# Rounding by writing 16-bit integers instead of adding and subtracting a large constant, in a cross-attention and mixture-of-experts kernel

## The chip, the cores and the metric

The kernel runs on one core of one Trainium2 chip. The metric is the device time of one execution in microseconds (us). Engines are named as in the profile: PE is TensorE, DVE VectorE, ACT ScalarE, POOL GpSimd and SP SyncE, which here only issues DMAs.

## The reference

2,048 tokens of width 256 go through a cross-attention to 512 keys with 16 heads of 16 channels, and then through eight experts, of which each token uses one. Queries and keys are rounded to whole multiples of a step per head and row, values per channel, probabilities to 0..255, the inputs of both feed-forward products per row, and the expert weights to -1, 0 or 1.

```
def _fq_sym(x, axis):                       # queries, keys, values
    s = jnp.maximum(jnp.max(jnp.abs(x), axis=axis, keepdims=True) / 127.0, 1e-08)
    return jnp.clip(jnp.round(x / s), -127.0, 127.0) * s
def _weight_quant(w):
    s = 1.0 / jnp.clip(jnp.mean(jnp.abs(w)), EPS, None)
    return jnp.clip(jnp.round(w * s), -1.0, 1.0) / s
def _act_quant(x):                          # inputs of both feed-forward products
    s = 127.0 / jnp.clip(jnp.max(jnp.abs(x), axis=-1, keepdims=True), EPS, None)
    return jnp.clip(jnp.round(x * s), -128.0, 127.0) / s
...
x = x + attention(layernorm(x), ctx)        # q, k, v by _fq_sym, softmax to 0..255
for e in range(8):                          # idx = argmax of the router's logits
    g, u = bitlinear(xf, wg[e]), bitlinear(xf, wu[e])
    y = bitlinear(jnp.square(jax.nn.relu(g)) * u, wd[e])
    out = out + jnp.where((idx == e)[:, None], y, 0.0)
```

## The kernel before

**Tiles and stages.** The tokens are cut into 16 tiles of 128. `run` writes out tiles 0 to 3, loops over tiles 4 to 11 in turns of four, and writes out 12 to 15. In a tile's turn t each engine works through eight units u, one for each pair of heads, and between them it does a slice of four other tiles: queries of t+1 and the first norm of t+2, projection and second norm of t-1 (`back1`), routing and gate/up product of t-2 (`ffn1`), hidden rounding of t-3 (`ffn2`), and down product of t-4 (`ffn3`). Every engine has its own queue in program order, written out by hand in `tile_work`; semaphores join them.

**The ring of a unit.** PE writes a pair's scores (L1355) into one of two PSUM buffers, DVE takes the maxima (`maxima`, L898), POOL makes the exponent's bias in two small instructions (`bias`, L692 and L696), ACT takes two exponentials (`exps`, L560), and PE may then write the scores of the pair after next into that buffer. The probabilities are transposed by DMAs that SP issues, for the product with the values (L1373).

**Rounding.** `MAGIC` is 1.5 x 2^23: an fp32 number to which it is added loses its fraction. POOL's `rounded` does it for both feed-forward inputs in two passes over 128x256: multiply by the inverse step and add (L668, into `a_m` or `h_m`), subtract (L673, into bf16 `a_q` or `h_q`). SP transposes the result by DMA (`turn_input`, `turn_hidden`) into `aT` or `hT`, and DVE multiplies it by the expert masks (`by_expert`, L1153, 64 times in all). In the last tile PE transposes `h_q` instead (L1580) and ACT copies it (L642). DVE scales a tile's queries into `q_s` (L882) and `query_rounded` (L889) adds and subtracts while it writes three copies into `q_rep`, which PE transposes.

**Set-up.** Before tile 0, DVE rounds the keys in two halves (`key_scaled` L945, `key_rounded` L950, then a split into three bf16 parts up to `key_part_2` L980) and the values (L1023, L1027), while ACT takes the sums of absolute weights (`weights_abs`, L499) and copies the turned keys out of PSUM (L588). All are in the queues' written order.

**Weights.** From unit 6 of tile 0 on, for 12 units, POOL scales two of the 24 weight matrices in each unit (`weights_scaled`, L765). One unit later ACT makes one of them ternary with Sign (L568), and DVE the other in two instructions, subtract and min (L1065), then max (L1069).

Of the kernel before, what the change touches and what calls it, by code (L numbers as in the profile page):

```python
# [1620 lines left out]
```

## Time and profile before

| | us |
|---|---|
| median of three runs | 390.46 |
| the three runs | 387.13, 390.46, 392.05 |
| the profiled execution | 387.19 |
| its span in the trace | 385.4 |

The span is what the trace covers of the profiled execution; some 1.8 us lie around it. All times of rows are from this one execution, and its own time is at the low end of the three runs.

### The profile page before, as it was taken

The numbers are of one execution on the slowest core, as the hardware profiler recorded it, in microseconds if no ns is written. First come the engines' busy times: TensorE is split into PE (matmuls) and PEld (weight loads), VectorE is DVE, ScalarE is ACT, GpSimd is POOL, SyncE is SP. The second block draws the span as 40 slices with busy tenths as digits, with TensorE's granted clock in tenths as the row PEclk, the third lists the DMA queues.
The fourth block names the chain that finished last, engine by engine and source line by source line (L and its number), as shares of the span: only waits on it lengthen the run. The fifth ranks groups of instructions, "written<-read, shape, count | busy, mean of one in ns | idle before, by whom it ended". The sixth has DMA issues, their size and how long they took to land.

```text
span 385.4 us, 9043 instructions
## 1 busy us (share of the span) xinstructions
PE 323.4 (84%) x2466; PEld 183.4 (48%) x2482; DVE 326.7 (85%) x720; ACT 294.5 (76%) x710; POOL 184.6 (48%) x537
## 2 busy tenths in 40 slices
PE   1955798879999989999989999899999898985953
PEld 0552244344545555555455555455555454544632
DVE  5797989998978999898987899989999989883641
ACT  1498698979888889888888788988888988883220
POOL 7331458864434545454544454545464635442322
PEclk9975556559588999898998899989899989897998
DMA  8973567546776968667876657675877786863000
GB/s 250 371 293 57 110 125 116 107 96 118 142 113 120 137 131 151 131 121 147 138 137 136 126 111 152 132 153 115 133 147 134 150 132 106 157 131 68 20 22 27
DMA packets 155746, 50.72 MB, mean 132 GB/s; under 512 B 146429, under 2 KB 153085, under 8 KB 155710
## 3 DMA queue, kind: packets, MB, share of 16 engines
q1 hardware_dynamic: 152990, 43.22, 59.4%
q10 hardware_dynamic: 2720, 7.08, 5.0%
q8 instruction: 15, 0.25, 0.3%
q14 instruction: 21, 0.17, 0.2%
HBM read 12.33 MB, written 2.10 MB: 37 GB/s over the span
## 4 chain that ended last, share of the span: by engine, by line
DVE 25%; PE 23%; ACT 20%; issue 19%; POOL 5%; DMA 4%; ACTq 2%; SPq 1%; DVEq 1%; POOLq 1%
ACT probs L560 13%; DVE s_max L898 12%; PE scores L1355 5%; PE front L1329 3%; POOL nb L696 3%; PE ffn L1478 2%; PE back L1445 2%; ACT w_scratch L499 2%; POOL nb L692 2%; DMA probsT<-probs 2%; PE ffn L1433 2%; DMA wkv_sb<-in_wkv 2%; PE heads_out L1373 2%; PE back L1462 2%; ACTq L490 2%
## 5 line engine op out<-in xcount | busy, mean ns | idle before, releaser
L560 ACT ACTIVATE probs<-scores,nb,q_scale 128x512 uint8<-128x512 f32 x256 | 196.9, 779 | 44.6 <-POOL nb L696 44.1
L898 DVE TENSOR_REDUCE s_max<-scores 128x2 f32<-128x1024 f32 x128 | 155.2, 1213 | 21.7 <-PE scores L1355 20.5
L1355 PE MATMUL scores<-kT,qT 48*128 48x512 bf16 x256 | 87.4, 437 | 22.3 <-ACT probs L560 17.9
L692 POOL TENSOR_TENSOR nb<-s_max,q_nscale 128x2 f32<-128x2 f32 x128 | 33.5, 262 | 136.0 <-DVE s_max L898 122.8
L1355 PEld LDWEIGHTS scores<-kT,qT 48*128 48x128 bf16 x256 | 20.2, 94 | 80.9 <-ACT probs L560 57.9
L1433 PE MATMUL ffn<-gu_w,am 128*128 128x512 bf16 x210 | 54.8, 382 | 1.1 <-issue 0.4
L1373 PEld LDWEIGHTS heads_out<-V,probsT 128*128 128x128 f16 x1024 | 37.6, 98 | 33.9 <-issue 25.1
L560 ACT ACTIVATION_READ_ACCUMULATOR probs<-scores,nb,q_scale 128x1 f32 x256 | 51.4, 201 | 0.0
L1373 PE MATMUL heads_out<-V,probsT 128*128 128x16 f16 x1024 | 46.4, 172 | 3.1 <-DMA probsT<-probs 3.1
L696 POOL TENSOR_TENSOR nb<-nb,ln_levels 128x2 f32<-128x2 f32 x128 | 40.6, 317 | 10.0
L1478 PE MATMUL ffn<-dn_w,hm 128*128 128x256 bf16 x256 | 39.9, 309 | 3.0 <-DVE hm L1153 3.0
L1478 PEld LDWEIGHTS ffn<-dn_w,hm 128*128 128x128 bf16 x256 | 27.1, 111 | 12.2 <-issue 5.5
L1433 PEld LDWEIGHTS ffn<-gu_w,am 128*128 128x128 bf16 x224 | 19.6, 99 | 19.7 <-issue 4.9
L1329 PE MATMUL front<-wq_sb,lnT 128*128 128x256 f32 x64 | 26.6, 513 | 0.0
L1153 DVE TENSOR_TENSOR hm<-maskT,hT 128x1024 bf16<-128x1024 bf16 x32 | 21.6, 682 | 5.7 <-issue 3.5
L1153 DVE TENSOR_TENSOR am<-maskT,aT 128x1024 bf16<-128x1024 bf16 x32 | 21.8, 682 | 3.9 <-ACT maskT L504 3.9
L1445 PE MATMUL back<-wp_sb,attnT 128*128 128x256 f32 x64 | 20.8, 458 | 0.0
L662 POOL TENSOR_TENSOR rstd<-var,minus_half 128x1 f32<-128x1 f32 x32 | 17.8, 556 | 2.5
L765 POOL TENSOR_SCALAR w_raw<-w_raw,w_inv 128x512 f32<-128x512 f32 x24 | 17.5, 740 | 0.0
L504 ACT ACTIVATE qT<-front 128x1024 bf16<-128x1024 bf16 x16 | 16.3, 1019 | 0.9 <-PE front L1339 0.9
L504 ACT ACTIVATE lnT<-front 128x256 f32<-128x256 f32 x16 | 6.3, 392 | 11.2 <-issue 11.2
L1316 PE MATMUL back<-rT,lnT 128*128 128x8 f32 x64 | 10.1, 266 | 5.4 <-ACT lnT L504 5.3
(168 smaller groups left out, 518.3 us busy)
## 6 DMA issues: line engine op xcount, KB each, us to landing
w_raw<-in_w_experts ACTq DMA_DIRECT2D x8, 768.0 KB, 10.1
x_ln<-in_x SPq DMA_DIRECT2D x16, 128.0 KB, 2.3
x_res<-in_x SPq DMA_DIRECT2D x16, 128.0 KB, 2.5
probsT<-probs SPq DMA_TRANSPOSE x128, 3.1
out_x<-y SPq DMA_DIRECT2D x16, 128.0 KB, 1.8
ctxT<-in_ctx_t ACTq DMA_DIRECT2D x1, 512.0 KB, 5.1
wkv_sb<-in_wkv SPq DMA_DIRECT2D x1, 512.0 KB, 6.6
bias_row<-in_biases SPq DMA_DIRECT2D x1, 260.0 KB
```

What stands on the lines that cost most here:

```text
L504: nc.scalar.activation(to, bank, func).then_inc(done.sem, 1)
L560: nc.scalar.activation(low[:, j, :, 0], scores[i][:, j, :], ACT.Exp, bias=nb[:, i, j:j + 1], scale=q_scale[:, parity(t), hd:hd + 1], accum ...
L692: nc.gpsimd.tensor_tensor(nb0[:, i, :], s_max[:, i, :], q_nscale[:, parity(t), 2 * pair:2 * pair + 2], ALU.mult) \
L696: nc.gpsimd.tensor_tensor(nb[:, i, :], nb0[:, i, :], ln_levels[:, :], ALU.add) \
L898: nc.vector.tensor_reduce(s_max[:, pair % 2, :], scores[pair % 2][:, :, :], axis=AX.X, op=ALU.max) \
L1153: nc.vector.tensor_tensor(to[:, c, :, :], maskT[:, parity(t), :, :], src[:, c, :].unsqueeze(1).broadcast_to([P, EXPERTS, P]), ALU.mult).th ...
L1329: ins = nc.tensor.matmul(front[:, 0:D], lnT1[:, c, :], wq_sb[:, c, :], start=False, stop=(c == DC - 1))
L1355: last = nc.tensor.matmul(scores[pair % 2][:, j, :], qT[r, parity(t), pair, :], kT[r, pair, :], start=True, stop=True)
L1373: last = nc.tensor.matmul(heads_out[:, hd * HD:(hd + 1) * HD], probsT[:, pair % RING, j * KC + k, :], V[:, k, hd * HD:(hd + 1) * HD], star ...
L1433: last = nc.tensor.matmul(gate_bank(t), am[:, c, e, :], gu_w[:, c, e, :, :].rearrange("p a n -> p (a n)"), start=(i == 0), stop=(i == DC * ...
L1445: nc.tensor.matmul(back[:, 0:D], attnT[:, c, :], wp_sb[:, c, :], start=False, stop=False)
L1478: last = nc.tensor.matmul(ffn[:, 0:D], hm[:, c, e, :], dn_w[:, c, e, :], start=(i == 0), stop=(i == DC * EXPERTS - 1))
```

## The change

Where a rounded number was made by adding and subtracting `MAGIC`, the product is now written to a tile of int16, and the write rounds. The int16 numbers are then read as they are: by DVE's mask product (`aT` and `hT` are int16, the masks and the result bf16), by the DMA transposes, by `key_value`, by copies into `q_rep` and `v_i`, and by ACT's Sign. POOL writes the scaled weights, with a min of 1, into the place of the bf16 weights (`gu_w`, `dn_w`), and DVE and ACT finish them there in place. For the last tile POOL gets one more copy, from int16 `h_q` to bf16 `h_last`, which PE transposes.

```diff
-        k_i = sb("k_i", [P, KC, D], fp32)
+        k_i = sb("k_i", [P, KC, D], i16)
-        v_s = sb("v_s", [P, DC, KEYS], fp32)
+        v_s = sb("v_s", [P, DC, KEYS], i16)
-        q_s = sb("q_s", [P, D], fp32)
+        q_s = sb("q_s", [P, D], i16)
-        a_m = sb("a_m", [P, D], fp32)
-        a_q = sb("a_q", [P, D], bf16)
-        aT = sb("aT", [P, DC, P], bf16)
+        a_q = sb("a_q", [P, D], i16)
+        aT = sb("aT", [P, DC, P], i16)
...
+        def rounded_weights(n):
+            return made(n).bitcast(i16)
...
-                    nc.scalar.activation(made(i), raw(i), ACT.Sign, bias=minus_magic[:, :]).then_inc(w_ready_act, 1)
+                    nc.scalar.activation(made(i), rounded_weights(i), ACT.Sign).then_inc(w_ready_act, 1)
...
-            def rounded(t, x, x_ready, nth, inverse, m, m_done, q, q_read, q_done):
+            def rounded(t, x, x_ready, nth, inverse, q, q_read, q_done):
                 after(pool, x_ready, t, nth)
-                carry(pool, "pool")
-                nc.gpsimd.tensor_scalar(m[:, :], x[:, :], inverse[:, :], MAGIC, ALU.mult, ALU.add) \
-                    .then_inc(m_done.sem, 1)
-                after(pool, m_done, t)
                 after(pool, q_read, shift(t, -1))
                 carry(pool, "pool")
-                nc.gpsimd.tensor_scalar(q[:, :], m[:, :], -MAGIC, 1.0, ALU.add, ALU.mult).then_inc(q_done.sem, 1)
+                nc.gpsimd.tensor_scalar(q[:, :], x[:, :], inverse[:, :], 1.0, ALU.mult, ALU.mult).then_inc(q_done.sem, 1)
...
-                nc.gpsimd.tensor_scalar(raw(n), raw(n), w_inv[:, m, e:e + 1], MAGIC, ALU.mult, ALU.add) \
+                nc.gpsimd.tensor_scalar(rounded_weights(n), raw(n), w_inv[:, m, e:e + 1], 1.0, ALU.mult, ALU.min) \
                     .then_inc(w_scaled, 1)
...
             hidden_rounded(LAST)
+            after(pool, h_q_done, LAST)
+            nc.gpsimd.tensor_copy(h_last[:, :], h_q[:, :]).then_inc(h_last_done, 1)
...
-                nc.vector.tensor_scalar(q_rep[:, :, 0:PARTS, :],
-                                        by_head(q_s[:, :]).unsqueeze(2).broadcast_to([P, HEADS, PARTS, HD]),
-                                        MAGIC, MAGIC, ALU.add, ALU.subtract).then_inc(q_rep_done.sem, 1)
+                nc.vector.tensor_copy(q_rep[:, :, 0:PARTS, :],
+                                      by_head(q_s[:, :]).unsqueeze(2).broadcast_to([P, HEADS, PARTS, HD])) \
+                    .then_inc(q_rep_done.sem, 1)
...
-            def key_scaled(i):
+            def key_rounded(i):
                 dve.wait_ge(k_chain[i], 3)
-                nc.vector.tensor_tensor(heads_of(k_s, i), heads_of(k_psum_v, i), spread(k_inv, i), ALU.mult) \
+                nc.vector.tensor_tensor(heads_of(k_i, i), heads_of(k_psum_v, i), spread(k_inv, i), ALU.mult) \
                     .then_inc(k_chain[i], 1)
-            def key_rounded(i):
-                dve.wait_ge(k_chain[i], 4)
-                nc.vector.tensor_scalar(k_i[:, half(i), :], k_s[:, half(i), :], MAGIC, MAGIC,
-                                        ALU.add, ALU.subtract).then_inc(k_chain[i], 1)
...
-                nc.vector.tensor_scalar(v_i[:, c, :], v_s[:, c, :], MAGIC, 0.0, ALU.subtract, ALU.add) \
-                    .then_inc(v_int_ready, 1)
+                nc.vector.tensor_copy(v_i[:, c, :], v_s[:, c, :]).then_inc(v_int_ready, 1)
...
                 for i in range(n, n + W_EACH, 2):
                     dve.wait_ge(w_scaled, i + 1)
-                    nc.vector.tensor_scalar(made(i), raw(i), MAGIC, 1.0, ALU.subtract, ALU.min) \
-                        .then_inc(w_clipped, 1)
-                for i in range(n, n + W_EACH, 2):
-                    dve.wait_ge(w_clipped, i // 2 + 1)
-                    nc.vector.tensor_scalar(made(i), made(i), -1.0, 1.0, ALU.max, ALU.mult).then_inc(w_ready, 1)
+                    nc.vector.tensor_scalar(made(i), rounded_weights(i), -1.0, 1.0, ALU.max, ALU.mult) \
+                        .then_inc(w_ready, 1)
```

`h_m`, `h_q` and `hT` are changed as `a_m`, `a_q` and `aT` are, and `hidden` now waits for `h_q_done` of the tile before in place of `h_m_done`. Three places in the queues show what moves. DVE in units 6 and 7 of tile 0, where it finishes two weight matrices, before and after:

```order
86 L898 TENSOR_REDUCE s_max<-scores 128x2
87 L1065 TENSOR_SCALAR gu_w<-w_raw 128x2x256
88 L1069 TENSOR_SCALAR gu_w<-gu_w 128x2x256
89 L898 TENSOR_REDUCE s_max<-scores 128x2
90 L852 BN_STATS bn<-x_ln 128x6
91 L1065 TENSOR_SCALAR dn_w<-w_raw 128x2x256
92 L1069 TENSOR_SCALAR dn_w<-dn_w 128x2x256
93 L898 TENSOR_REDUCE s_max<-scores 128x2
```
```order
83 L893 TENSOR_REDUCE s_max<-scores 128x2
84 L1052 TENSOR_SCALAR gu_w<-gu_w 128x2x256
85 L893 TENSOR_REDUCE s_max<-scores 128x2
86 L847 BN_STATS bn<-x_ln 128x6
87 L1052 TENSOR_SCALAR dn_w<-dn_w 128x2x256
88 L893 TENSOR_REDUCE s_max<-scores 128x2
```
The instruction L1065 is gone at each of its twelve places, and the one left (L1069 before, L1052 after) still stands behind the unit's other DVE work and ahead of the next maxima.

POOL in the last tiles, from `input_rounded` of the last tile to its last result, before and after:

```order
457 L668 TENSOR_SCALAR a_m<-ln,a_inv 128x256
458 L673 TENSOR_SCALAR a_q<-a_m 128x256
459 L735 TENSOR_TENSOR c<-a_step 128x1
460 L668 TENSOR_SCALAR h_m<-h,h_mul 128x256
461 L673 TENSOR_SCALAR h_q<-h_m 128x256
462 L751 TENSOR_TENSOR y_scale<-h_abs,sel 128x1
463 L740 TENSOR_TENSOR c<-a_step,sel 128x1
464 L743 TENSOR_TENSOR h_scale<-c 128x1
465 L758 TENSOR_TENSOR y<-y_part,x 128x256
466 L668 TENSOR_SCALAR h_m<-h,h_mul 128x256
467 L673 TENSOR_SCALAR h_q<-h_m 128x256
468 L751 TENSOR_TENSOR y_scale<-h_abs,sel 128x1
469 L758 TENSOR_TENSOR y<-y_part,x 128x256 x2
```
```order
444 L667 TENSOR_SCALAR a_q<-ln,a_inv 128x256
445 L729 TENSOR_TENSOR c<-a_step 128x1
446 L667 TENSOR_SCALAR h_q<-h,h_mul 128x256
447 L745 TENSOR_TENSOR y_scale<-h_abs,sel 128x1
448 L734 TENSOR_TENSOR c<-a_step,sel 128x1
449 L737 TENSOR_TENSOR h_scale<-c 128x1
450 L752 TENSOR_TENSOR y<-y_part,x 128x256
451 L667 TENSOR_SCALAR h_q<-h,h_mul 128x256
452 L813 CAST h_last<-h_q 128x256
453 L745 TENSOR_TENSOR y_scale<-h_abs,sel 128x1
454 L752 TENSOR_TENSOR y<-y_part,x 128x256 x2
```
Each rounding is one instruction instead of two, but behind the last one stands the new copy into `h_last`, so that two passes are left there.

DVE in the set-up, from the first half's scaled keys to the second half's, before and after:

```order
28 L945 TENSOR_TENSOR k_s<-scores,k_inv 128x512
29 L931 TENSOR_REDUCE k_max<-scores 128x32
30 L950 TENSOR_SCALAR k_i<-k_s 128x512
31 L936 TENSOR_SCALAR k_step<-k_max 128x32
32 L955 TENSOR_TENSOR k_q<-k_i,k_step 128x512
33 L941 RECIPROCAL k_inv<-k_step 128x32
34 L960 CAST k_rep<-k_q 128x32x16
35 L945 TENSOR_TENSOR k_s<-scores,k_inv 128x512
36 L964 TENSOR_TENSOR k_r<-k_q,k_rep 128x512
37 L950 TENSOR_SCALAR k_i<-k_s 128x512
```
```order
27 L940 TENSOR_TENSOR k_i<-scores,k_inv 128x512
28 L926 TENSOR_REDUCE k_max<-scores 128x32
29 L931 TENSOR_SCALAR k_step<-k_max 128x32
30 L945 TENSOR_TENSOR k_q<-k_i,k_step 128x512
31 L936 RECIPROCAL k_inv<-k_step 128x32
32 L950 CAST k_rep<-k_q 128x32x16
33 L940 TENSOR_TENSOR k_i<-scores,k_inv 128x512
```
The two instructions L950 are gone; the rest of the keys' chain keeps its order.

## Rows read from the trace of the kernel before

**Rows 1.** Page, part 1: busy us, share of the span, instructions.

```profile
PE 323.4 (84%) x2466; PEld 183.4 (48%) x2482; DVE 326.7 (85%) x720; ACT 294.5 (76%) x710; POOL 184.6 (48%) x537
```
**Rows 2.** Busy time in stretches: length, PE, PEld, DVE, ACT, POOL, PEclk, DMA share, GB/s.

```profile
52.00:90.00 38.00, 32.22 (x205) 16.52 (x206) 36.34 (x73) 32.30 (x75) 29.75 (x65) 0.57 0.60 107
90.00:320.00 230.00, 211.71 (x1749) 119.95 (x1757) 208.66 (x459) 196.43 (x484) 111.25 (x362) 0.92 0.72 134
```
**Rows 3.** Waits: who waited for whom, us in total, times, longest.

```profile
POOL nb L692 <- DVE s_max L898: 122.8, 102, 8.0
...
POOL a_q L673 <- POOL a_m L668: 3.6, 16, 0.3
```
**Rows 4.** Groups, the weights: out<-in, shapes, xcount, busy us, mean ns, idle before.

```profile
L765 POOL TENSOR_SCALAR w_raw<-w_raw,w_inv 128x512 f32<-128x512 f32 x24 | 17.5, 740 | 0.0
...
L568 ACT ACTIVATE gu_w<-w_raw,minus_magic 128x512 bf16<-128x512 f32 x8 | 5.8, 722 | 0.0
...
L1065 DVE TENSOR_SCALAR gu_w<-w_raw 128x512 bf16<-128x512 f32 x8 | 4.0, 494 | 0.0
...
L1069 DVE TENSOR_SCALAR gu_w<-gu_w 128x512 bf16<-128x512 bf16 x8 | 3.5, 439 | 0.3
...
L1065 DVE TENSOR_SCALAR dn_w<-w_raw 128x512 bf16<-128x512 f32 x4 | 2.4, 607 | 0.0
```
**Rows 5.** Timeline of DVE, two maxima of tile 1: start us, us.

```profile
70.97 1.21 DVE L898 TENSOR_REDUCE s_max<-scores 128x2 f32<-128x1024 f32 x1
...
77.70 1.21 DVE L898 TENSOR_REDUCE s_max<-scores 128x2 f32<-128x1024 f32 x1
```
**Rows 6.** Timeline of PE, the scores that these two maxima read.

```profile
69.56 1.28 PE L1355 MATMUL scores<-kT,qT 48*128 48x512 bf16 x2 [0.16 <-ACT probs L560]
...
75.61 0.61 PE L1355 MATMUL scores<-kT,qT 48*128 48x512 bf16 x2
```
**Rows 7.** Groups: maxima, roundings and their nearest neighbours in size or type.

```profile
L898 DVE TENSOR_REDUCE s_max<-scores 128x2 f32<-128x1024 f32 x128 | 155.2, 1213 | 21.7 <-PE scores L1355 20.5 <-issue 0.3
...
L889 DVE TENSOR_SCALAR q_rep<-q_s 128x768 bf16<-128x768 f32 x16 | 8.8, 549 | 0.0
...
L668 POOL TENSOR_SCALAR a_m<-ln,a_inv 128x256 f32<-128x256 f32 x16 | 8.5, 531 | 5.8 <-DVE a_inv L1113 5.8
...
L673 POOL TENSOR_SCALAR a_q<-a_m 128x256 bf16<-128x256 f32 x16 | 6.5, 404 | 3.6 <-POOL a_m L668 3.6
...
L950 DVE TENSOR_SCALAR k_i<-k_s 128x512 f32<-128x512 f32 x2 | 2.6, 1292 | 0.0
...
L955 DVE TENSOR_TENSOR k_q<-k_i,k_step 128x512 f32<-128x512 f32 x2 | 1.4, 682 | 0.0
...
L1027 DVE TENSOR_SCALAR v_i<-v_s 128x512 f16<-128x512 f32 x2 | 0.8, 420 | 0.0
...
L724 POOL TENSOR_TENSOR V_half<-V 128x512 f16<-128x512 f16 x1 | 1.2, 1152 | 0.0
```
**Rows 8.** Timeline of DVE, the maxima after a tile's query rounding in the loop.

```profile
208.37 1.23 DVE L898 TENSOR_REDUCE s_max<-scores 128x2 f32<-128x1024 f32 x1 [1.85 <-PE scores L1355]
```
**Rows 9.** Timeline of ACT in the set-up: the first copy of turned keys.

```profile
24.42 1.02 ACT L588 ACTIVATE kT<-back 128x1024 bf16<-128x1024 bf16 x1
```
**Rows 10.** Timeline of DVE in the set-up: the last instruction of the keys' first half.

```profile
22.55 0.41 DVE L980 CAST k_rep<-k_s 128x512 bf16<-128x512 f32 x1
```
**Rows 11.** Timeline of DVE in the last 15 us.

```profile
372.52 1.29 DVE L1153 TENSOR_TENSOR hm<-maskT,hT 128x1024 bf16<-128x1024 bf16 x2 [3.48 <-issue]
373.73 0.41 DVE L1161 TENSOR_TENSOR h<-g_square,scores 128x256 f32<-128x256 f32 x1
```
**Rows 12.** Timeline of ACT in the last 15 us.

```profile
372.25 0.42 ACT L542 ACTIVATE g_square<-g_relu 128x256 f32<-128x256 f32 x1
```
**Rows 13.** Groups: the mask product of the gate/up input.

```profile
L1153 DVE TENSOR_TENSOR am<-maskT,aT 128x1024 bf16<-128x1024 bf16 x32 | 21.8, 682 | 3.9 <-ACT maskT L504 3.9
```
**Rows 14.** Groups: ACT's sums of absolute weights.

```profile
L499 ACT ACTIVATE w_scratch<-w_raw 128x512 bf16<-128x512 f32 x15 | 9.4, 629 | 0.4
```

More of the change, by code:

```diff
@@ L21, in cross_attention_moe @@
     fp32, bf16, fp16 = mybir.dt.float32, mybir.dt.bfloat16, mybir.dt.float16
-    u8, u16, i32 = mybir.dt.uint8, mybir.dt.uint16, mybir.dt.int32
+    u8, i16 = mybir.dt.uint8, mybir.dt.int16
     ALU = mybir.AluOpType
@@ L100, in cross_attention_moe @@
         eps = sb("eps", [P, 1], fp32)
-        minus_magic = sb("minus_magic", [P, 1], fp32)
         first_exp = sb("first_exp", [P, 1], fp32)
@@ L181, in cross_attention_moe @@
         y_scale = sb("y_scale", [P, 2, 1], fp32)
-        h_m = sb("h_m", [P, D], fp32)
-        h_q = sb("h_q", [P, D], bf16)
-        hT = sb("hT", [P, DC, P], bf16)
+        h_q = sb("h_q", [P, D], i16)
+        h_last = sb("h_last", [P, D], bf16)
+        hT = sb("hT", [P, DC, P], i16)
         hm = sb("hm", [P, DC, EXPERTS, P], bf16)
@@ L746, in hidden_rounded @@
             def hidden_rounded(t):
-                rounded(t, h, h_chain, 4, h_mul, h_m, h_m_done, h_q, hT_done, h_q_done)
+                rounded(t, h, h_chain, 4, h_mul, h_q, hT_done, h_q_done)
             def result_scale(t):
@@ L941, in key_inverse, with key_value @@
                 nc.vector.reciprocal(flat(k_inv, i), flat(k_step, i)).then_inc(k_chain[i], 1)
-            def key_scaled(i):
+            def key_rounded(i):
                 dve.wait_ge(k_chain[i], 3)
-                nc.vector.tensor_tensor(heads_of(k_s, i), heads_of(k_psum_v, i), spread(k_inv, i), ALU.mult) \
+                nc.vector.tensor_tensor(heads_of(k_i, i), heads_of(k_psum_v, i), spread(k_inv, i), ALU.mult) \
                     .then_inc(k_chain[i], 1)
-            def key_rounded(i):
+            def key_value(i):
                 dve.wait_ge(k_chain[i], 4)
-                nc.vector.tensor_scalar(k_i[:, half(i), :], k_s[:, half(i), :], MAGIC, MAGIC,
-                                        ALU.add, ALU.subtract).then_inc(k_chain[i], 1)
-            def key_value(i):
-                dve.wait_ge(k_chain[i], 5)
                 nc.vector.tensor_tensor(heads_of(k_q, i), heads_of(k_i, i), spread(k_step, i), ALU.mult) \
@@ L976, in key_part_2 @@
             def key_part_2(i):
-                dve.wait_ge(k_chain[i], 10)
+                dve.wait_ge(k_chain[i], 9)
                 if i == 0:
@@ L985, in _ @@
             key_inverse(0)
-            key_scaled(0)
+            key_rounded(0)
             key_max(1)
-            key_rounded(0)
             key_step(1)
@@ L992, in _ @@
             key_part_0(0)
-            key_scaled(1)
+            key_rounded(1)
             key_rest_0(0)
-            key_rounded(1)
             key_part_1(0)
@@ L1022, in _ @@
             for c in range(DC):
-                nc.vector.tensor_scalar(v_s[:, c, :], scores[1][:, c, :], v_inv[:, c:c + 1], MAGIC,
-                                        ALU.mult, ALU.add).then_inc(v_chain, 1)
+                nc.vector.tensor_scalar(v_s[:, c, :], scores[1][:, c, :], v_inv[:, c:c + 1], 1.0,
+                                        ALU.mult, ALU.mult).then_inc(v_chain, 1)
             for c in range(DC):
                 dve.wait_ge(v_chain, DC + 3 + c)
-                nc.vector.tensor_scalar(v_i[:, c, :], v_s[:, c, :], MAGIC, 0.0, ALU.subtract, ALU.add) \
-                    .then_inc(v_int_ready, 1)
+                nc.vector.tensor_copy(v_i[:, c, :], v_s[:, c, :]).then_inc(v_int_ready, 1)
             maxima((None, 0), 0)
@@ L1159, in hidden @@
                 after(dve, square_done, t)
-                after(dve, h_m_done, shift(t, -1))
+                after(dve, h_q_done, shift(t, -1))
                 nc.vector.tensor_tensor(h[:, :], g_square[:, :], gate_bank(t)[:, D:2 * D], ALU.mult) \
@@ L1576, in _ @@
                 down(NEXT_LAST, part)
-            after(pe, h_q_done, LAST)
+            pe.wait_ge(h_last_done, 1)
             for c in range(DC):
-                last = nc.tensor.transpose(front_b[:, c, :], h_q[:, c * P:(c + 1) * P], ident_b[:, :])
+                last = nc.tensor.transpose(front_b[:, c, :], h_last[:, c * P:(c + 1) * P], ident_b[:, :])
             last.then_inc(last_hT_psum, 1)
```

16 lines of the change are left out of this document (6 added, 10 removed).

## The prediction

> **What bounds the kernel now.** I read the page's first part, then the stretches, the waits, the groups, and the timelines at the places that the diff touches. DVE is the fullest vector engine with 326.7 us busy of 385.4, ACT follows with 294.5, and POOL has 184.6 [rows 1]. The share alone doesn't say that DVE's time is the kernel's, so look at the stretches. From 90 to 320 us, the steady tiles, PE is busy 211.7 of 230 us and DVE 208.7, each with some 20 us of gaps: no engine is full, and the ring of maxima, bias, exponentials and scores paces the tile. From 52 to 90 us, where the weights are made ternary, DVE is busy 36.34 of 38 us, while ACT has 5.7, PE 5.8 and POOL 8.3 us free [rows 2]. This is the one long stretch in which DVE itself sets the pace. POOL is nearly always early for its part in the ring: 102 of its 128 bias pairs waited for the maxima, 122.8 us in all [rows 3].
>
> **Part 1, the weights (the term that counts).** DVE loses L1065: eight times 494 ns and four times 607 ns, 6.4 us, some 0.53 us in each of twelve units. What stays reads 2-byte numbers and writes 2-byte numbers as L1069 did before, so I keep its 439 ns [rows 4]. How much of this reaches the path? Compare the maxima with the scores that they read. The maxima at 77.70 us start 1.48 us after their scores are there (75.61 + 0.61): DVE was late, and 0.53 us less in front of them counts in full. The maxima at 70.97 us start 0.13 us after theirs (69.56 + 1.28): PE was late too, and what DVE saves there only turns into a wait for scores [rows 5, 6]. Of the twelve maxima behind such a weight, eight are like the first and four like the second. Eight times 0.53 is 4.2 us. I take off 0.7 us, since ACT would then be nearly full: 32.3 us of work in about 34 [rows 2]. **Term: -3.5 us**, bounds 0 (the ring takes it all) and -6.4.
>
> ACT's Sign now reads 2-byte numbers and no bias. Its nearest row is the Abs of the same size, 629 ns against 722: at most 12 times 0.09, 1.1 us of ACT, which is what leaves room for the term above; I count nothing more [rows 4, 14]. POOL's 24 scalings write int16 in place of fp32. No row shows a write of int16 by POOL. A pass with a 2-byte output takes 404 ns where one with a 4-byte output takes 531, so the scaling at 740 ns might fall to about 560; at the other end stands the slowest 128x512 of POOL with 2-byte numbers, 1152 ns, which has two inputs [rows 4, 7]. I keep 740, because type and size apart it is the same operation. The upper end is a rival below.
>
> **Part 2, the queries.** L889 takes 549 ns, 16 times. The copy of int16 in its place lies between that (no gain) and the L1069 kind: 439 ns for 512 elements, and at best some 0.36 us if 2-byte numbers run at twice the rate. That is up to 0.19 us a tile, 3.0 us in all of DVE's time [rows 4, 7]. It stands in unit 3, and the maxima that come next in the loop waited 1.85 us for their scores, because PE was in the projection and the gate product [rows 8]. **Term: 0**, bounds 0 and -3.0; if that cover were gone, it would be the 3.0.
>
> **Part 3, keys and values.** Two L950 of 1292 ns, 2.6 us, leave DVE's queue in the set-up, and L1027 may lose a third of its 420 ns, twice [rows 7]. But ACT copies the turned keys in its written order behind the sums of absolute weights: the keys' first half was ready at 22.96 us (22.55 + 0.41), and ACT began its copy at 24.42 without having been idle [rows 9, 10]. The second half stands behind three more such sums. What is late next is ACT's queue, not DVE. **Term: 0**, bounds 0 and -2.9. `key_value` reads int16 and fp32 together and stays at one element at a time, 682 ns [rows 7].
>
> **Part 4, both feed-forward inputs.** Each rounding loses one POOL pass and the wait between the passes: 0.40 us and 3.6 / 16 = 0.23 us, 0.63 us, 32 times less one [rows 3, 7]. In the loop this is 1.3 us a tile of an engine that then waits for the maxima anyway, and the transposes that SP issues for it, `aT` and `hT`, go out up to 0.6 us earlier to a reader half a tile away. Nothing is queued behind a new wait; the wait for the first pass is gone. `hidden` now waits for the only pass of the tile before, which is over seven units earlier. Term in the loop: 0.
>
> In the tail it shows once. The mask products of the next-to-last tile's hidden values start at 372.52 us, after DVE sat idle 3.48 us for the chain h, POOL, transpose. They take 1.29 us, and the last tile's `h` queues behind them until 373.73, though its input (ACT, 372.25 + 0.42) was ready at 372.67 [rows 11, 12]. With `h_q` of that tile 0.63 us earlier the products and `h` move up by the same, which is less than the 1.06 us that `h` had to spare. From `h` on, the chain is the path to the end. **Term: -0.6 us.** The last rounding itself keeps two passes, because `h_last` comes behind `h_q`: 0, give or take 0.1.
>
> **Part 5, the mask products, which only change their type.** 64 instructions multiply bf16 masks by what was bf16 and is now int16. They take 682 ns for 1024 elements; the product of 512 fp32 numbers takes 682 ns too, so they run at two elements at a time today [rows 7, 13]. No row has an int16 operand. The bounds are 682 ns, no change, and the one-at-a-time rate, 1213 ns for 1024 elements in the maxima [rows 7]. I take no change: DVE's 2-byte rows show fp16 and bf16 alike treated as 2-byte numbers. **Term: 0**, bounds 0 and +34.0 (64 times 0.531) of DVE's time.
>
> The Trainium skill speaks to this in "Vector Engine (DVE) Microarchitecture Reference", section 5.1: two-source operations run two elements at a time when every source and the destination is of 2 bytes, with unit steps; it asks for width, not for a float type. By that rule the term is 0; no run here shows it for int16 yet.
>
> **The sum.** -3.5 - 0.6 = -4.1 us. Against the profiled execution, 387.19, that is 383.1. This execution lies 3.3 us below the median of the three runs, so against the median it is 390.46 - 4.1 = **386.4 us**, 1.0% faster. The measurement can tell about 2% from no change, 7.8 us, so my forecast would read as the same.
>
> **Rivals.**
> 1. *The ring takes it all.* Scores, exponentials and PE pace the ternary stretch as they pace the loop, and DVE only waits longer. For it: the four maxima with next to no spare; PE's granted clock there is 0.57, near the lower of its two levels (1.2 of 2.4 GHz), so scores come late. Against it: DVE's gaps of 1.7 us in 38. Only the tail's 0.6 us is left: 389.9.
> 2. *DVE's time is the kernel's.* Everything that DVE sheds from 52 us on counts: 6.4 + 3.0 + 0.6 = 10.0 us, 380.5. For it: 85% and 96% busy. Against it: the 1.85 us of cover over the query copy.
> 3. *Int16 breaks the paired rate of the mask products (the slower side).* The 64 products take 1213 ns instead of 682, 34 us more. The loop's 21.3 us of DVE gaps can hide at most that much, and part of these gaps are waits in other units; I count 14 us hidden, so +20 - 4 = 406, between 399 and 420. It decides beyond 2% once a product grows by some 0.4 us (64 times 0.4 is 26; less 14 and 4.1 it is 7.8). For it: no row here mixes an integer with a float. Against: rows of other 2-byte types.
> 4. *POOL writes int16 slowly.* At 1152 ns a scaling, POOL has 24 times 0.41, 9.9 us more, 39.6 us of work in a stretch of 38. POOL's bias pair then comes late in every unit: the stretch grows to about 40.5, +2.5 and -0.6: 392.4. The Trainium skill, "GPSIMD: programming the Q7 cores", section Data Types and Layout, says that with fp32 arithmetic each element passes the write converter whatever its type is, which speaks for an unchanged price; no run here shows it yet.
>
> **Chances.** Forecast 0.45, rival 1 0.20, rival 2 0.14, rival 3 0.12, rival 4 0.06, something unforeseen 0.03. Faster by over 2% (below 382.7): 0.13, nearly all of rival 2. Slower by over 2% (above 398.3): 0.14, rival 3 and most of the unforeseen. Within 2%: 0.73. The range of 8 in 10 runs from rival 2's time to just above rival 4's: 380.5 to 393. The forecast's own range is 384 to 389.
>
> **What the profile after would show.** Right: the mask products at 682 ns; the remaining ternary instruction at or below 439 ns; POOL's scalings near 740 ns; the maxima in the ternary stretch some 0.3 us closer together on average, with new waits for scores; ACT's first copy of keys still at about 24.4 us with DVE idle ahead of it; tiles in the loop as long as before; `h` of the last tile starting about 0.6 us sooner behind the gate product. Wrong: mask products above 1.1 us, scalings above 0.9 us, or a loop tile whose length changes by more than 0.2 us, which fourteen times over would be as large as my whole sum.

## The result, and the profile after

| | before | after |
|---|---|---|
| median of four runs, us | 390.72 | 413.55 |
| the runs | 387.13 to 392.05 | 412.52 to 415.9 |
| profiled execution, its span | 387.19, 385.4 | 414.5, 412.7 |

The changed kernel is slower: the ratio is 1.061, with a 95% interval of 1.052 to 1.070. The forecast was 386.4, with a range of 380.5 to 393. Ratios here and below leave out executions that fell in a slower state, while medians are of all of them, so the two can differ by up to 0.7%. The page after, its span and part 1, answers to [rows 1]:

```profile
span 412.7 us, 8965 instructions
...
PE 326.1 (79%) x2466; PEld 183.3 (44%) x2482; DVE 318.2 (77%) x705; ACT 294.7 (71%) x710; POOL 198.3 (48%) x506
```
DVE sheds 8.5 us and POOL takes 13.7 us more. POOL's total was to fall by some 13 us (32 passes of 404 ns), so something on POOL grew by far more than that. The same stretches as [rows 2]: the fixed one from 52 to 90 us, and the loop, which now lies later (length, PE, PEld, DVE, ACT, POOL, PEclk, DMA share, GB/s):

```profile
52.00:90.00 38.00, 19.57 (x116) 8.71 (x116) 19.69 (x36) 18.73 (x45) 37.01 (x39) 0.54 0.41 74
114.30:352.77 238.47, 217.35 (x1786) 122.47 (x1797) 209.84 (x465) 200.06 (x492) 104.15 (x345) 0.92 0.70 132
```
From 52 to 90 us it is now POOL that is full, 37.0 of 38 us, and DVE and ACT are half idle. The roles have turned round. Which instruction it is shows in the groups (out<-in, shapes, count, busy, mean ns, idle before), which answer to [rows 4, 7]:

```profile
L759 POOL TENSOR_SCALAR gu_w<-w_raw,w_inv 128x512 int16<-128x512 f32 x16 | 32.0, 2009 | 0.0
...
L759 POOL TENSOR_SCALAR dn_w<-w_raw,w_inv 128x512 int16<-128x512 f32 x8 | 16.1, 2015 | 0.0
...
L667 POOL TENSOR_SCALAR a_q<-ln,a_inv 128x256 int16<-128x256 f32 x16 | 8.4, 527 | 6.3 <-DVE a_inv L1097 6.3
```
One scaling of a weight matrix takes 2009 to 2015 ns where L765 took 740. The other POOL operation of the change, `a_q`, also writes int16 and takes 527 ns, where `a_m` took 531 with fp32. So the new output type alone did not make POOL slow. The chain of waits from 57 us on (start, length, what) shows what the slow scalings do:

```profile
57.23 1.97 POOL dn_w L759
59.19 1.97 POOL gu_w L759
61.16 0.16 POOL nb L686
...
61.40 0.20 POOL nb L690
61.60 1.97 POOL gu_w L759
```
In this stretch the path to the end runs through POOL alone. The bias pair of each unit stands in POOL's queue behind two scalings, so each unit of the ring takes 4 us and more for them. The stretch can be measured without choosing its edges by hand, from ACT's copy of tile 1's queries to that of tile 3's. Before, in ACT's timeline (start, length):

```profile
47.46 1.02 ACT L504 ACTIVATE qT<-front 128x1024 bf16<-128x1024 bf16 x1
...
67.65 1.01 ACT L504 ACTIVATE qT<-front 128x1024 bf16<-128x1024 bf16 x1
...
90.71 1.02 ACT L504 ACTIVATE qT<-front 128x1024 bf16<-128x1024 bf16 x1
```
and after:

```profile
47.67 1.02 ACT L502 ACTIVATE qT<-front 128x1024 bf16<-128x1024 bf16 x1
...
80.67 1.00 ACT L502 ACTIVATE qT<-front 128x1024 bf16<-128x1024 bf16 x1
...
114.30 1.02 ACT L502 ACTIVATE qT<-front 128x1024 bf16<-128x1024 bf16 x1 [0.46 <-PE front L1323]
```
That is 43.25 us before and 66.63 after: **23.4 us** of the profiled difference of 27.3. The rest is 4.2 us in the loop (twelve tiles, 234.3 and 238.5 us), 0.2 us ahead of the stretch, and -0.5 us in the tail. The profiled execution of the kernel before was a quick one: the medians differ by 22.8 us, which is what the stretch and the tail give by themselves (23.4 less 0.5). The loop's 4.2 us are taken up under what stays open.

Four places that the prediction named, after. The DVE groups that changed type:

```profile
L1137 DVE TENSOR_TENSOR am<-maskT,aT 128x1024 bf16<-128x1024 bf16 x32 | 21.9, 684 | 5.2 <-ACT maskT L502 5.2
...
L884 DVE CAST q_rep<-q_s 128x768 bf16<-128x768 int16 x16 | 5.6, 350 | 0.0
...
L1052 DVE TENSOR_SCALAR gu_w<-gu_w 128x512 bf16<-128x512 int16 x8 | 4.2, 531 | 6.9 <-POOL gu_w L759 6.7
...
L1015 DVE CAST v_i<-v_s 128x512 f16<-128x512 int16 x2 | 0.5, 286 | 0.0
```
The mask products (L1137) take 684 ns, as in [rows 13] (the row gives the type of the masks; `aT` is int16): int16 with bf16 keeps the paired rate, two elements at a time. The query copy L884 takes 350 ns for 549, and the values' copy 286 for 420. DVE in a loop tile, answering to [rows 8]:

```profile
229.76 0.35 DVE L884 CAST q_rep<-q_s 128x768 bf16<-128x768 int16 x1
230.03 0.69 DVE L1137 TENSOR_TENSOR am<-maskT,aT 128x1024 bf16<-128x1024 bf16 x1
232.76 1.23 DVE L893 TENSOR_REDUCE s_max<-scores 128x2 f32<-128x1024 f32 x1 [2.05 <-PE scores L1339]
```
The maxima behind the query copy now wait 2.05 us for their scores where they waited 1.85: in this tile the 0.2 us saved went into the wait. ACT's first copy of turned keys, answering to [rows 9], in the set-up:

```profile
24.75 1.00 ACT L586 ACTIVATE kT<-back 128x1024 bf16<-128x1024 bf16 x1
```
It starts no earlier than before, again without idle time ahead of it, though DVE's part was ready at 22.48 us instead of 22.96. Last, the tail, answering to [rows 11]:

```profile
400.04 1.29 DVE L1137 TENSOR_TENSOR hm<-maskT,hT 128x1024 bf16<-128x1024 bf16 x2 [2.87 <-issue]
401.25 0.42 DVE L1145 TENSOR_TENSOR h<-g_square,scores 128x256 f32<-128x256 f32 x1
```
DVE's wait for the chain through POOL and the transpose is 2.87 us where it was 3.48.

In the ternary stretch the prediction named the remaining instruction at or below 439 ns; L1052 takes 531, and 654 on the down matrices.

### The profile page after: what moved, and what is told of

The parts are those of the page before. It is cut to its first block, busy times and chain, and to the rows that moved or that the text cites. A ratio compares the mean times of both kernels' runs of the same rounds, so it can differ in the third digit from the quotient of the medians.

```text
span 412.7 us, 8965 instructions
## 1 busy us (share of the span) xinstructions
PE 326.1 (79%) x2466; PEld 183.3 (44%) x2482; DVE 318.2 (77%) x705; ACT 294.7 (71%) x710; POOL 198.3 (48%) x506
## 4 chain that ended last, share of the span: by engine, by line
PE 25%; POOL 19%; ACT 17%; DVE 17%; issue 15%; DMA 3%; ACTq 2%; POOLq 1%; DVEq 0%; SPq 0%
ACT probs L558 11%; DVE s_max L893 10%; POOL gu_w L759 8%; PE scores L1339 6%; PE ffn L1417 5%; POOL dn_w L759 4%; PE back L1429 4%; POOL nb L690 3%; POOL nb L686 3%; ACT w_scratch L497 2%; ACT maskT L502 2%; PE back L1431 2%; PE heads_out L1357 2%; DMA probsT<-probs 2%; DMA wkv_sb<-in_wkv 2%
## 5 line engine op out<-in xcount | busy, mean ns | idle before, releaser
L686 POOL TENSOR_TENSOR nb<-s_max,q_nscale 128x2 f32<-128x2 f32 x128 | 34.7, 271 | 153.4 <-DVE s_max L893 138.5
L1417 PE MATMUL ffn<-gu_w,am 128*128 128x512 bf16 x210 | 57.7, 398 | 1.9 <-issue 1.5
L690 POOL TENSOR_TENSOR nb<-nb,ln_levels 128x2 f32<-128x2 f32 x128 | 37.6, 294 | 10.0
L1462 PE MATMUL ffn<-dn_w,hm 128*128 128x256 bf16 x256 | 38.6, 303 | 2.4 <-DVE hm L1137 2.4
L759 POOL TENSOR_SCALAR gu_w<-w_raw,w_inv 128x512 int16<-128x512 f32 x16 | 32.0, 2009 | 0.0
L1462 PEld LDWEIGHTS ffn<-dn_w,hm 128*128 128x128 bf16 x256 | 26.5, 108 | 10.4 <-issue 4.1
L1417 PEld LDWEIGHTS ffn<-gu_w,am 128*128 128x128 bf16 x224 | 20.5, 104 | 22.2 <-issue 8.7
L1137 DVE TENSOR_TENSOR am<-maskT,aT 128x1024 bf16<-128x1024 bf16 x32 | 21.9, 684 | 5.2 <-ACT maskT L502 5.2
L1137 DVE TENSOR_TENSOR hm<-maskT,hT 128x1024 bf16<-128x1024 bf16 x32 | 21.6, 683 | 5.0 <-issue 2.9
L1313 PE MATMUL front<-wq_sb,lnT 128*128 128x256 f32 x64 | 24.4, 475 | 0.0
L1429 PE MATMUL back<-wp_sb,attnT 128*128 128x256 f32 x64 | 22.7, 493 | 0.0
L660 POOL TENSOR_TENSOR rstd<-var,minus_half 128x1 f32<-128x1 f32 x32 | 17.8, 557 | 2.5
L566 ACT ACTIVATE gu_w<-gu_w 128x512 bf16<-128x512 int16 x8 | 5.0, 629 | 17.6 <-POOL gu_w L759 17.6
L759 POOL TENSOR_SCALAR dn_w<-w_raw,w_inv 128x512 int16<-128x512 f32 x8 | 16.1, 2015 | 0.0
```

Of the source, the lines that this page charges most:

```text
L686: nc.gpsimd.tensor_tensor(nb0[:, i, :], s_max[:, i, :], q_nscale[:, parity(t), 2 * pair:2 * pair + 2], ALU.mult) \
L690: nc.gpsimd.tensor_tensor(nb[:, i, :], nb0[:, i, :], ln_levels[:, :], ALU.add) \
L759: nc.gpsimd.tensor_scalar(rounded_weights(n), raw(n), w_inv[:, m, e:e + 1], 1.0, ALU.mult, ALU.min) \
L1137: nc.vector.tensor_tensor(to[:, c, :, :], maskT[:, parity(t), :, :], src[:, c, :].unsqueeze(1).broadcast_to([P, EXPERTS, P]), ALU.mult).th ...
L1417: last = nc.tensor.matmul(gate_bank(t), am[:, c, e, :], gu_w[:, c, e, :, :].rearrange("p a n -> p (a n)"), start=(i == 0), stop=(i == DC * ...
L1429: nc.tensor.matmul(back[:, 0:D], attnT[:, c, :], wp_sb[:, c, :], start=False, stop=False)
```

## The experiments

The first four runs shared one chip and one set of runs of the kernel before (median 391.91). The next four (389.72) and the last two (391.48) did so too. Each ratio is to the runs of its own set. The diffs are cut to the lines that matter and shortened (`...`).

**1. The min moved to VectorE.**

```diff
-  nc.gpsimd.tensor_scalar(rounded_weights(n), raw(n), w_inv[...], 1.0, ALU.mult, ALU.min)
+  nc.gpsimd.tensor_scalar(rounded_weights(n), raw(n), w_inv[...], 1.0, ALU.mult, ALU.mult)
-  nc.vector.tensor_scalar(made(i), rounded_weights(i), -1.0, 1.0, ALU.max, ALU.mult)
+  nc.vector.tensor_scalar(made(i), rounded_weights(i), -1.0, 1.0, ALU.max, ALU.min)
```

> The changed kernel with one operation moved: GpSimd scales the 24 weight matrices by multiply and multiply by 1.0 into int16, and the min of 1 goes to VectorE, in the place of its multiplication by 1.0 (max of -1, then min of 1). The result is the same. In the trace of the changed kernel the scaling takes 2009 ns where it took 740 before, while the other int16 writes of GpSimd (multiply, multiply; 128x256) take 503 to 527 ns as before. Theory A, the min is what is slow on GpSimd: the scaling falls to 650 to 780 ns, the 23.4 us that the stretch of the weights grew by are gone, and the kernel lands where the prediction had it, 384 to 389 us. Theory B, the int16 write of this shape is slow: the scaling stays near 2009 ns and the time near 413 us.

Measured: 384.71 us, ratio **0.988** (0.982 to 0.995), against 1.061 for the change as it came. The groups of this kernel:

```profile
L759 POOL TENSOR_SCALAR gu_w<-w_raw,w_inv 128x512 int16<-128x512 f32 x16 | 11.1, 699 | 0.0
...
L759 POOL TENSOR_SCALAR dn_w<-w_raw,w_inv 128x512 int16<-128x512 f32 x8 | 5.8, 719 | 0.0
...
L566 ACT ACTIVATE gu_w<-gu_w 128x512 bf16<-128x512 int16 x8 | 5.1, 637 | 0.0
...
L1052 DVE TENSOR_SCALAR gu_w<-gu_w 128x512 bf16<-128x512 int16 x8 | 2.9, 360 | 0.0
```
The scaling falls to 699 and 719 ns with the same int16 output to the same place. Theory A, that the min is what is slow, holds. The stretch between the two copies is 40.16 us, with POOL at 27.3 us of work and DVE at 33.9 (before: 43.25, 30.6 and 41.1). First this kernel, then the kernel before, in the columns of [rows 2]:

```profile
47.89:88.05 40.16, 36.59 (x232) 18.65 (x232) 33.93 (x70) 36.02 (x89) 27.31 (x68) 0.56 0.68 121
```

```profile
47.46:90.71 43.25, 37.08 (x233) 18.65 (x233) 41.14 (x83) 37.34 (x88) 30.59 (x70) 0.57 0.62 112
```
**2. A min in the kernel before, all in fp32.**

```diff
-  nc.gpsimd.tensor_scalar(raw(n), raw(n), w_inv[...], MAGIC, ALU.mult, ALU.add)
+  nc.gpsimd.tensor_scalar(raw(n), raw(n), w_inv[...], 1.0, ALU.mult, ALU.min)
-  nc.vector.memset(minus_magic[:, :], -MAGIC)
+  nc.vector.memset(minus_magic[:, :], 0.0)
-  nc.vector.tensor_scalar(made(i), raw(i), MAGIC, 1.0, ALU.subtract, ALU.min)
+  nc.vector.tensor_scalar(made(i), raw(i), 0.0, 1.0, ALU.subtract, ALU.min)
```

> The kernel before, with the scaling of the weights on GpSimd as multiply and min of 1.0, still from fp32 to fp32 in place; nothing int16 in it. VectorE then subtracts 0 and Sign has a bias of 0, so this kernel leaves out the rounding of the expert weights. Theory A (the min is slow whatever the output): the scaling takes 1.9 to 2.1 us and the time is 408 to 420 us. Theory B (the int16 output is slow) or a third, that only min together with int16 is slow: the scaling stays near 740 ns and the time within 1% of the kernel before.

Measured: 413.11 us, ratio 1.060 (1.052 to 1.068). The scaling in it:

```profile
L765 POOL TENSOR_SCALAR w_raw<-w_raw,w_inv 128x512 f32<-128x512 f32 x24 | 48.1, 2014 | 0.0
```
With `min` of 1.0 in place of `add` of `MAGIC`, 740 ns become 2014, without any int16, and the time grows as much as by the whole change. The 1.0 is not the reason: run 1 has it too, as a factor, at 699 ns. VectorE and ScalarE do the same operations as before with a constant of 0. This closes the question of the type from the other side.

**3. Everything but the weights.** The weights part is put back as before, Sign's bias included; the rest of the diff stays.

```diff
-  nc.gpsimd.tensor_scalar(rounded_weights(n), raw(n), w_inv[...], 1.0, ALU.mult, ALU.min)
+  nc.gpsimd.tensor_scalar(raw(n), raw(n), w_inv[...], MAGIC, ALU.mult, ALU.add)
-  nc.vector.tensor_scalar(made(i), rounded_weights(i), -1.0, 1.0, ALU.max, ALU.mult)
+  nc.vector.tensor_scalar(made(i), raw(i), MAGIC, 1.0, ALU.subtract, ALU.min)
+  nc.vector.tensor_scalar(made(i), made(i), -1.0, 1.0, ALU.max, ALU.mult)
```

> The changed kernel with its weights part put back as before: GpSimd multiplies and adds the constant in fp32, VectorE subtracts, min, max in two instructions, Sign with the bias. Queries, keys, values and both feed-forward inputs stay int16. If the weights carry the whole loss: within 1% of the kernel before, 387 to 392 us, with the loop's tiles near 19.5 us. If the int16 numbers cost something in the loop too, where the changed kernel's twelve tiles took 4.2 us longer in all (19.87 us a tile against 19.53): 394 us or more.

Measured: 392.14 us, ratio 1.004 (0.999 to 1.009). The weights carry the whole loss. Int16 queries, keys, values and inputs are worth nothing that these times can tell (the 0.6 us expected of the tail is less than the interval), though DVE is busy 322.2 us in this kernel for 326.7 and POOL 170.8 for 184.6. Its twelve loop tiles took 239.0 us in the profiled execution, 19.9 us each, where 19.5 had been expected; see what stays open.

**4. A min where POOL has time.** The first run's kernel, with the rounding of the inputs as multiply and min of 127.

```diff
-  nc.gpsimd.tensor_scalar(q[:, :], x[:, :], inverse[:, :], 1.0, ALU.mult, ALU.mult)
+  nc.gpsimd.tensor_scalar(q[:, :], x[:, :], inverse[:, :], 127.0, ALU.mult, ALU.min)
```

> The kernel of the first run, and the rounding of both feed-forward inputs on GpSimd as multiply and min of 127.0 in place of multiply and multiply by 1.0 (128x256, int16 out, 32 times). The numbers are at most 127 anyway, so the result is the same. Theory A says that a min costs GpSimd some 2.5 ns more an element (1269 ns over 512): the 503 to 527 ns become 1.1 to 1.2 us. Theory B: they stay near 515 ns. As GpSimd waits for the maxima in the loop, the 0.65 us a pass should be hidden there, and the time grow by 0 to 4 us over the first run; if GpSimd's time in the loop counts, by 32 times 0.65, 21 us.

Measured: 385.83 us, ratio 0.989 (0.980 to 0.997), against 0.988 for the first run. The two groups:

```profile
L667 POOL TENSOR_SCALAR a_q<-ln,a_inv 128x256 int16<-128x256 f32 x16 | 19.1, 1196 | 6.3 <-DVE a_inv L1097 6.2
L667 POOL TENSOR_SCALAR h_q<-h,h_mul 128x256 int16<-128x256 f32 x16 | 18.7, 1167 | 11.6 <-DVE h_mul L1166 11.6
```
The passes grow by 669 and 664 ns, 2.6 ns an element, as much an element as the scalings (2009 less 699 over 512 elements is 2.6). Of the 21.3 us (32 times 0.666) at most some 1 us shows in the median. POOL's work in the twelve loop tiles grew from 104.5 to 120.9 us, while its waits for the maxima in the whole kernel fell from 136.4 to 124.1 us. The same slow operation costs 26.5 us in the stretch of the weights (66.63 less 40.16) and next to nothing in the loop.

**5. The weights part alone.** The kernel before, with only the weights in the form of the first run.

```diff
-  nc.gpsimd.tensor_scalar(raw(n), raw(n), w_inv[...], MAGIC, ALU.mult, ALU.add)
+  nc.gpsimd.tensor_scalar(rounded_weights(n), raw(n), w_inv[...], 1.0, ALU.mult, ALU.mult)
-  nc.vector.tensor_scalar(made(i), raw(i), MAGIC, 1.0, ALU.subtract, ALU.min)
-  nc.vector.tensor_scalar(made(i), made(i), -1.0, 1.0, ALU.max, ALU.mult)
+  nc.vector.tensor_scalar(made(i), rounded_weights(i), -1.0, 1.0, ALU.max, ALU.min)
```

> The kernel before with the weights part alone, in the form of the first run: GpSimd multiplies and multiplies by 1.0 into int16, VectorE takes max and min in one instruction, Sign reads int16. Queries, keys, values and inputs keep the large constant. From the stretch of the weights (between the query copies of tiles 1 and 3: 43.25 us before, 40.16 us in the first run) this should gain 3 us by itself: ratio 0.985 to 0.995. If the first run's gain of 1.2% came from the other parts, this one stays at 1.00; but the run with the weights undone was at 1.004 [0.999, 1.009], so I expect the gain to be here.

Measured: 387.03 us, ratio 0.990 (0.986 to 0.994). The gain of the first run is here.

**6. The first run again, beside it.**

> The first run's kernel again, beside the weights part alone and the one with the pass put back: 384 to 389 us, ratio 0.982 to 0.995. If queries, keys, values and inputs as int16 are worth nothing beyond the tail's 0.6 us, it lies within 0.5% of the weights alone.

Measured: 384.78 us, ratio 0.984 (0.979 to 0.989). By the ratios that is 0.6% below run 5, a little more than the 0.5% expected, with intervals that overlap. Whether the other parts add some 2 us stays open: run 3 gives them none.

**7. A VectorE pass put back.**

```diff
+  nc.vector.tensor_scalar(raw(i), raw(i), 1.0, 0.0, ALU.mult, ALU.add)      # ahead of
   nc.vector.tensor_scalar(made(i), rounded_weights(i), -1.0, 1.0, ALU.max, ALU.min)
```

> The first run's kernel with a second VectorE instruction ahead of each of its twelve ternary ones (raw weights times 1.0 plus 0.0, fp32 to fp32, 128x512, in place; nobody reads the result), about as long as the one that the change took out, 0.4 to 0.6 us. If VectorE's time sets the pace of the weights' stretch, as the prediction had it for eight of twelve units, the stretch goes back from 40.2 us to 43 us or a little more, and the ratio to the kernel before from 0.988 to 0.995 or above. If instead the cheaper Sign (629 to 645 ns for 722) or GpSimd (699 for 740) made the gain, the stretch stays within 1 us of 40.2.

Measured: 388.88 us, ratio 0.992 (0.987 to 0.996); the first run's kernel beside it had 0.984. The added pass and ACT's Sign:

```profile
L1053 DVE TENSOR_SCALAR w_raw<-w_raw 128x512 f32<-128x512 f32 x12 | 6.4, 531 | 0.0
...
L567 ACT ACTIVATE gu_w<-gu_w 128x512 bf16<-128x512 int16 x8 | 5.0, 628 | 0.0
```
Twelve passes of 531 ns, 6.4 us as L1065 had, and the stretch goes from 40.2 us to 43.4, as expected; the ratio of 0.992 is short of the 0.995 expected. Sign stays at its new 628 ns, so it is not Sign that gave the 3 us. It is VectorE's removed pass, with what it does to its neighbours: beside it GpSimd's scalings went from 699 and 719 ns to 723 and 772, and the ternary instruction itself on the gate and up matrices from 360 to 439. These shares were not separated. Half of the pass's 6.4 us, not all, reaches the path.

**8. Max and add.** The first run's kernel; the 16 gate and up matrices get multiply and max of -1.0, the 8 down matrices multiply and add of 0.0.

```diff
-  ... w_inv[...], 1.0, ALU.mult, ALU.mult)
+  ... w_inv[...], -1.0, ALU.mult, ALU.max)     # gate, up
+  ... w_inv[...], 0.0, ALU.mult, ALU.add)      # down
```

> The first run's kernel with other second operations in GpSimd's scaling: multiply and max of -1.0 for the 16 gate and up matrices, multiply and add of 0.0 for the 8 down matrices, all from fp32 to int16. The result is the same. If GpSimd is slow at any operation that compares, the 16 take 2.0 us and the 8 take 0.70 to 0.75 us, and the time grows by some 12 to 17 us over the first run; if only the min is slow, all take 0.70 to 0.75 us.

Measured: 400.49 us in one run, 15.8 us above the first run, within the 12 to 17 expected.

```profile
L760 POOL TENSOR_SCALAR gu_w<-w_raw,w_inv 128x512 int16<-128x512 f32 x16 | 31.9, 2001 | 0.0
...
L763 POOL TENSOR_SCALAR dn_w<-w_raw,w_inv 128x512 int16<-128x512 f32 x8 | 5.6, 697 | 0.0
```
The max is as slow as the min, the add as fast as the multiplication.

**9. Min first, and subtract.**

```diff
-  ... w_inv[...], 1.0, ALU.mult, ALU.mult)
+  ... 1.0e6, w_inv[...], ALU.min, ALU.mult)    # gate, up
+  ... w_inv[...], 0.0, ALU.mult, ALU.subtract) # down
```

> The first run's kernel with other pairs of operations in GpSimd's scaling, fp32 to int16: min of a million first and then multiply by the inverse step for the 16 gate and up matrices (no weight comes near it), multiply and subtract 0.0 for the 8 down matrices. The result is the same. If a min is slow wherever it stands in the pair, the 16 take about 2.0 us as with the min or max behind the product, and the time is near the 400.5 us of the max; if only the second place is slow, 0.70 to 0.75 us. The subtraction is expected at 0.70 to 0.75 us.

Measured: 415.8 us in one run, not near the 400.5 expected of a slow min.

```profile
L760 POOL TENSOR_SCALAR gu_w<-w_raw,w_inv 128x512 int16<-128x512 f32 x16 | 32.7, 2046 | 1.6
...
L763 POOL TENSOR_SCALAR dn_w<-w_raw,w_inv 128x512 int16<-128x512 f32 x8 | 16.3, 2041 | 0.4
```
The min is slow in the first place too; in this pair the per-partition factor has moved to the second place, and the two were not tried apart. The subtraction, which I had expected at 0.70 to 0.75 us, takes 2041 ns, and it is why the time is 15 us above the 400.5. So it is not comparing alone that is slow: of the pairs tried with a per-partition factor, multiply with multiply and multiply with add are fast, and min, max and subtract are slow.

**10. The min on 8 of the 24.** The first run's kernel, with the min for the down matrices alone.

```diff
-  ... w_inv[...], 1.0, ALU.mult, ALU.mult)
+  ... w_inv[...], 1.0, ALU.mult, ALU.min)      # down only
```

> The first run's kernel with the min of 1.0 on GpSimd for the 8 down matrices alone, so 8 slow scalings instead of 24. GpSimd then has 8 times 1.3, 10.4 us more than the first run's 27.3 us of work between the query copies of tiles 1 and 3, 40.2 us long: 37.7 us. The three stretches with a slow scaling in all or two thirds of them show GpSimd about 9 us short of full (57.6 of 66.6, 47.2 of 55.8 us). If GpSimd sets the pace from there on, the stretch is near 46 us and the time 5 to 6 us above the first run; if gaps in single units still absorb one slow scaling, as they absorb 0.66 us a rounding in the loop, the stretch stays below 43 us.

Measured: 391.67 us, ratio 1.004 (0.998 to 1.010), 7 us above the first run, where 5 to 6 were expected.

```profile
L763 POOL TENSOR_SCALAR dn_w<-w_raw,w_inv 128x512 int16<-128x512 f32 x8 | 16.1, 2012 | 0.0
...
L760 POOL TENSOR_SCALAR gu_w<-w_raw,w_inv 128x512 int16<-128x512 f32 x16 | 11.0, 691 | 0.0
```
The stretch is 45.5 us, near the 46 expected. Three kernels between the same two copies, in the columns of [rows 2]: first this one, then run 8 with 16 slow scalings, then the changed kernel with 24:

```profile
48.41:93.91 45.50, 36.52 (x232) 18.53 (x232) 34.33 (x70) 36.73 (x89) 36.72 (x68) 0.60 0.58 108
```

```profile
47.91:103.75 55.84, 38.71 (x232) 18.95 (x232) 36.61 (x70) 37.31 (x89) 47.16 (x68) 0.52 0.51 89
```

```profile
47.67:114.30 66.63, 38.18 (x231) 18.86 (x232) 36.44 (x70) 37.34 (x88) 57.57 (x68) 0.56 0.41 74
```
POOL's work is 36.7, 47.2 and 57.6 us; the stretch is 8.8, 8.7 and 9.1 us longer. This gap is not a constant: with 24 slow scalings it is 10.1 us in run 2 (58.2 of 68.25 us) and 12.2 in run 9 (59.0 of 71.1). Who sets the pace shows more directly between the start of the first scaling and the end of the last, first in this run, then in the changed kernel, then in the first run:

```profile
53.43:87.74 34.31, 25.75 (x167) 12.88 (x167) 26.90 (x55) 27.97 (x65) 33.29 (x56) 0.60 0.56 103
```

```profile
52.69:107.95 55.26, 28.34 (x175) 13.51 (x175) 29.59 (x56) 28.58 (x65) 54.24 (x56) 0.56 0.35 64
```

```profile
52.90:81.16 28.26, 25.00 (x162) 12.65 (x163) 24.18 (x51) 26.77 (x64) 23.35 (x56) 0.56 0.69 123
```
POOL is busy 33.3 of 34.3 us with 8 slow scalings and 54.2 of 55.3 with 24, but 23.4 of 28.3 with none. So POOL sets the pace while it scales, already with 8 slow scalings, and its free time in the longer stretch lies before and behind them.

## Why the prediction was wrong

**The step that failed** is in part 1, on POOL's 24 scalings: "I keep 740, because type and size apart it is the same operation." It was not. The diff replaces `MAGIC, ALU.mult, ALU.add` by `1.0, ALU.mult, ALU.min`, and I read that line for its output type alone. The second operation is what costs: 2009 ns against 699 with multiply (runs 1 and 2). What followed from it failed too: POOL, counted as the engine with time to spare, was full while it scaled, and the bias pairs behind its scalings held up the ring, 23.4 us in all, where the term had -3.5 us. The upper bound, 1152 ns, failed as well. It came from an instruction of another kind, and no POOL row before has a min at all, so nothing in the profile bounded its price from above.

**Rival 4 was right in its mechanism and wrong in its price.** It let a slow scaling fill POOL, delay the bias pairs and lengthen the stretch by what POOL's free time does not cover. With the measured price that working gives the result: 24 times 1.27 us is 30.5; POOL had 8.25 us free from 52 to 90 us [rows 2]; 22.2 us are left, and 23.4 were measured. That they agree so well owes something to the edges: between the two copies POOL had 12.7 of 43.25 us free, which leaves 17.8. It named int16 as the cause, which run 2 refutes, and it had a chance of 0.06.

**Part 1, DVE's pass.** Predicted -3.5 us. Without the slow operation the stretch shrank by 3.1 us (run 1), and putting a pass back returned 3.2 (run 7). That answers rival 1, by which nothing would be gained there. DVE shed more in the stretch than the term counted, 7.2 us (41.1 to 33.9) for 6.4, and less than half of it reached the path; the 439 ns kept for the remaining instruction were 360 and 472 in run 1. Comparing each maxima's start with the end of its scores gave the right size.

**Part 2, queries.** Right: 350 ns, and in the tile looked at the saved 0.2 us turned up as a longer wait for the scores. Run 3, which has this saving, is no faster than the kernel before, which speaks against rival 2.

**Part 3, keys and values.** Right: ACT's copy starts at 24.75 us for 24.42, whatever DVE sheds.

**Part 4, inputs.** The loop's term of 0 agrees with run 3. The tail's wait is shorter by 0.61 us, as worked out. From the last copy of queries to the end the profiled executions took 60.4 us before and in run 5, which lacks this part, and 59.9 in the changed kernel and 59.8 in run 3, which have it. POOL's time in the loop has the cover claimed for it: run 4 adds 16.4 us of work there, and the twelve tiles took 236.5 us for 234.9, less than two executions of one kernel differ by.

**Part 5, mask products.** Right at 683 to 684 ns; rival 3 did not happen. The rule of the Trainium skill cited there ("Vector Engine (DVE) Microarchitecture Reference", section 5.1), width and not float type, holds for int16 with bf16 in this trace, at 684 ns for 1024 elements.

**The sum.** The change with its one slow operation moved (run 1 and its repeat) takes 384.7 and 384.8 us, ratios of 0.988 and 0.984, against a forecast of 386.4, a ratio of 0.990. That is another kernel than the one forecast, so it bears out the other terms and not the forecast. The sign of the whole was lost in one operation of one line.

**What stays open.** The changed kernel's loop took 4.2 us more than the kernel before in the profiled executions, 0.35 us a tile, more than the 0.2 that the prediction gave as a sign of error. A difference of this size needs no change of the kernel: runs 1 and 6 are the same kernel, and its twelve tiles took 234.9 and 239.6 us. Nor does it follow the type: they took 231.1 us in run 2, which has no int16, and 233.7 in run 7 and 239.0 in run 3, which have nearly all of it. Part of it goes with the granted clock. Before, three loop tiles had a granted clock of 1.00 and took 18.4 to 18.7 us, the other nine 19.1 to 20.3; in the changed kernel two had it and took 18.6 us, the other ten 19.6 to 20.4. What decides which tiles have it is not shown. Why GpSimd is slow at these pairs was not looked for either.

## What to carry to other kernels

Price every operation of an instruction, not just its size and types: in one that is "the same" but for the second of its two operations, that may be the whole price. An operation without a row in the profile has no upper bound, and where its engine would become full by it, that deserves a chance of its own. A clamp is worth placing where the engine takes it for nothing: VectorE did max and min in one instruction, in the place of a max and a multiplication that it had to do anyway (360 ns on average on a gate or up matrix in run 1).

## What the runs showed of the hardware

- GpSimd, `tensor_scalar` of 512 fp32 elements with a per-partition factor: multiply with multiply 691 to 721 ns (723 to 772 in run 7, beside the added VectorE pass), multiply with add 697 (int16 out) or 740 (fp32 out), multiply with min 2009 to 2015 (int16 or fp32 out), max 2001, subtract 2041, min first and then multiply 2046. For 256 elements: multiply with multiply 503 to 527, multiply with min 1167 to 1196.
- An int16 output cost GpSimd no more than fp32: 527 against 531 ns for 256 elements, 697 against 740 for multiply with add, 2009 to 2015 against 2014 for multiply with min.
- VectorE ran int16 with bf16 at its paired rate (683 to 684 ns for 1024 elements, 682 with bf16 alone). Its copy of 768 int16 numbers to bf16 took 350 ns, for the 549 of the add and subtract from fp32 in whose place it stands.
- The last VectorE instruction on a weight matrix took 531 ns on average for gate and up in the changed kernel and 360 in run 1, with the same size and types. How long GpSimd's scalings run beside it does not explain this. In the changed kernel five of the twelve took 0.28 to 0.29 us and seven 0.77 us, nearly all of them wholly within a slow scaling; in run 9, beside scalings of 2.04 us, all twelve took 0.28 to 0.29 us. What decides is not shown.
